# An attention and mixture-of-experts layer on eight cores: loads of k, q and v in a ring, first projections by head pairs, and the softmax sums inverted by log and exp on ScalarE

**Trace summary.** How to read it: one execution, slowest core, us unless ns; L and a number is a source line. 1 busy time by engine, 2 the same in 40 slices (tenths; PEclk the granted TensorE clock), 3 DMA queues, 4 the chain that set the end, 5 groups by cost and what they waited for, 6 DMA issues and landing times.

```text
span 4316.5 us, 45722 instructions; the slowest of 8 cores (4200.9 to 4316.5 us)
## 1 busy us (share of the span) xinstructions
PE 2920.5 (68%) x13873; PEld 1195.4 (28%) x13873; DVE 1610.3 (37%) x2321; ACT 1427.2 (33%) x1842; POOL 616.4 (14%) x591
## 2 busy tenths in 40 slices
PE   1556647577477677758878773799999999887000
PEld 0212212222122222212222222344444444454000
DVE  1566535544443443434242323110111111111999
ACT  0213223244354455546567660111111111122111
POOL 0000000000000000000000001322223221331544
PEclk9788868788788879978888886899999999999555
DMA  8334656758956777952222312755545555785665
GB/s 137 91 68 116 81 102 112 99 132 123 110 128 125 94 168 126 109 128 80 75 82 76 90 38 59 259 189 196 209 165 212 192 184 191 236 279 189 208 204 180
DMA packets 186282, 608.78 MB, mean 141 GB/s; under 512 B 61747, under 2 KB 88996, under 8 KB 156356
## 3 DMA queue, kind: packets, MB, share of 16 engines
q0 software_dynamic: 57744, 335.02, 33.2%
q1 hardware_dynamic: 128308, 270.83, 22.1%
HBM read 568.98 MB, written 179.47 MB: 173 GB/s over the span
## 4 chain that ended last, share of the span: by engine, by line
PE 57%; DVE 21%; issue 7%; DMA 6%; another core or an unknown queue 4%; ACT 3%; SPq 1%; DVEq 0%; ACTq 0%; POOL 0%; POOLq 0%
PE sc L907 13%; PE bank L843 10%; PE bank L922 9%; PE sc L823 8%; PE bank L759 5%; DVE rr_s L1182 5%; DVE rr_s L1181 5%; PE sc L922 3%; PE bank L779 3%; PE bank L768 2%; DVE ym L1401 2%; DMA q_sp<-stg 2%; ACT pr L986 2%; DVE att_s L1186 1%
## 5 line engine op out<-in xcount | busy, mean ns | idle before, releaser
L986 ACT ACTIVATE pr<-sc 128x1024 bf16<-128x1024 f32 (+3 forms) x1152 | 1057.2, 958 | 937.1 <-PE sc L823 922.2
L843 PE MATMUL bank<-pr,vb 128*128 128x512 bf16 (+3 forms) x2304 | 737.5, 401 | 357.2 <-DVE att_s L1186 261.1
L823 PE MATMUL sc<-qb,kb 64*128 64x512 bf16 (+3 forms) x2304 | 471.5, 405 | 332.4 <-DMA qb<-q_sp 182.5
L907 PE MATMUL sc<-xt,w1s 128*128 128x512 bf16 (+1 forms) x2944 | 586.9, 363 | 112.4 <-ACT h_s L1009 84.0
L1009 ACT ACTIVATE h_s<-sc,b1s 128x512 bf16<-128x512 f32 (+1 forms) x368 | 224.4, 622 | 1096.3 <-PE sc L907 887.3
L922 PE MATMUL bank<-w2s,h_s 128*128 128x512 bf16 x1872 | 416.4, 379 | 0.0
L907 PEld LDWEIGHTS sc<-xt,w1s 128*128 128x128 bf16 x2944 | 296.7, 102 | 400.2 <-issue 162.2
L843 PEld LDWEIGHTS bank<-pr,vb 128*128 128x128 bf16 x2304 | 216.1, 107 | 619.4 <-issue 512.0
L823 PEld LDWEIGHTS sc<-qb,kb 64*128 64x128 bf16 x2304 | 118.9, 94 | 848.6 <-issue 846.8
L1372 DVE TENSOR_TENSOR eo<-sc,b2s 128x512 f32<-128x512 f32 x39 | 27.0, 692 | 783.7 <-PE sc L922 783.7
L637 POOL DMA_INDIRECT tok_sp<-tok_id,tok_slot x64 | 62.4, 975 | 1341.8 <-DVE tok_slot L1164 1333.2
(11 more groups left out here) (161 smaller groups left out, 2470.2 us busy)
## 6 DMA issues: line engine op xcount, KB each, us to landing
eo_sp<-eo SPq DMA_DIRECT2D x78, 512.0 KB
w1b<-w1l POOLq DMA_DIRECT2D x16, 2048.0 KB, 26.6
w2b<-w2l POOLq DMA_DIRECT2D x16, 2048.0 KB, 23.0
x<-xr SPq DMA_DIRECT2D x32, 512.0 KB, 4.1
y<-xr SPq DMA_DIRECT2D x32, 512.0 KB, 6.1
y_sp<-y SPq DMA_DIRECT2D x32, 512.0 KB
yl<-y_sp SPq DMA_DIRECT2D x32, 512.0 KB, 4.4
out<-zz SPq DMA_DIRECT2D x32, 512.0 KB, 2.9
```

The lines of the kernel that those rows point to most:

```text
L823: ins = e.matmul(sc2[g % 2][:, hs * T + lo:(hs + 1) * T], kb[b][hs * 64:hs * 64 + 64, kt * 128:(kt + 1) * 128], qb[b][hs * 64:hs * 64 + 64 ...
L843: ins = e.matmul(bank[4 + hs][:, lo:T], vb[b][:, kt * VW + hs * 64:kt * VW + hs * 64 + 128], pr_s[g % 4][:, hs * T + lo:(hs + 1) * T], sta ...
L907: ins = e.matmul(bank[i % 3][:, 0:N], w1s[b][fc // 4][:, dc * 512 + (fc % 4) * 128:dc * 512 + (fc % 4) * 128 + 128], xt[b][:, dc * 512:dc ...
L986: e.activation(pr_s[g % 4].ap().rearrange("p (h t) -> p h t", h=2)[:, :, lo:T], sc2[g % 2].ap().rearrange("p (h t) -> p h t", h=2)[:, :, l ...
```

**Starting point.**

- median of 3 runs: 4356.12 us (4346.57 to 4369.96)
- profiled execution, its own time: 4318.07 us, span 4316.5 us on its slowest core (7)
- cores' spans and mean granted TensorE clock: 4200.9 to 4316.5 us, 0.830 to 0.836
- busy: PE, DVE, ACT, POOL: 2920.5 (68%), 1610.3 (37%), 1427.2 (33%), 616.4 us (14%)
- chain that ended last: PE 57%, DVE 21%, issue 7%, DMA 6%, ACT 3%

**Computes.**

```python
# L0_attn_x: [8, 4096, 1024]; each core has one x: [4096, 1024]
n = layernorm(x)
q, k, v = rope(n @ Wq.T), rope(n @ Wk.T), n @ Wv.T        # 16 heads of 64
scores = einsum('bhqd,bhkd->bhqk', q, k) / sqrt(64)
probs  = softmax(where(causal, scores, -1e9))
x = x + merge_heads(einsum('bhqk,bhkd->bhqd', probs, v)) @ Wo.T
n = layernorm(x)
logits = n @ Wg + bg
topk_vals, topk_idx = top_k(logits, 2)                    # of 8 experts
h  = relu(n @ W1[e] + b1[e]);  eo = h @ W2[e] + b2[e]     # hidden 2048, top 2 experts
y  = sum(eo_of_topk * softmax(topk_vals)) + n
x  = x + gamma * layernorm(y) + beta
```

**Patch.** It has four parts. The first stage computes only k and q of two head pairs and half of v; the other projections of block 0 move into block 0, and those of block 1 are divided between blocks 0 and 1 (and so on, with most of the later blocks unchanged). The weights are loaded in two pieces each, those of the first heads ahead; the first stage waits for the identity alone. k and v lie in a ring of 16 units of 512 keys, which holds eight head pairs of a short block and two of the longest, with four q buffers; each pair is loaded when its stores are planned and the pairs that lay in its place are read. The eight stores of a pair of halves of k or q become one. Where the first pair of the next block is loaded by then (`flow`), its scores are issued beside the last steps of the block before. For the sums, ScalarE takes two logs out of PSUM and one exp with scale -1, VectorE copies the product out of PSUM, and the next pair waits for logs and copies; the multiplication comes a step later from SBUF. The weight casts on GpSimd's queue run in blocks 1 to 6, before in blocks 0 to 5. The change of the plan's weights (`cap`, `share`) is part of it.

```diff
+def projections(c, part):
+
+
+    def kq(P):
+        return [(w, c, P, ab) for w in "kq" for ab in range(2)]
+
+    def v(hf):
+        return [("v", c, tt, hf) for tt in range(4)]
+
+    if part == 0:
+        return [("ln", c, tt) for tt in range(4)] + kq(0) + v(0)
+    if part == 1:
+        return kq(1) + v(1)
+    return kq(2) + kq(3)
+
...
-        proj += [("q", c, P, ab) for P in range(4) for ab in range(2)]
+
+    b = qc - 1
+    if qc == -1:
+        proj = projections(0, 0)
+    elif qc == 0:
+        proj = projections(0, 1) + projections(0, 2) + projections(1, 0) + projections(1, 1)
+    elif qc == 1:
+        proj = projections(1, 2) + projections(2, 0) + projections(2, 1) + projections(2, 2)
+    elif qc + 1 < NT:
+        proj = projections(qc + 1, 0) + projections(qc + 1, 1) + projections(qc + 1, 2)
+    else:
+        proj = []
     tail = []
     if 0 <= b:
         for r in range(7):
...
+    early = 0.85 if qc >= 2 else 1.0
+    at = [(early * (i + 0.5) / len(proj), 0, x) for i, x in enumerate(proj)]
     at += [((i + 0.5) / len(tail), 1, x) for i, x in enumerate(tail)]
     return [x for _, _, x in sorted(at, key=lambda y: y[:2])]
+
+
+def kv_place(hpg):
+
+
+    u = hpg // 8 + 1
+    if u <= 2:
+        return 2 * (hpg % 8), u
+    if u <= 4:
+        return 4 * (hpg % 4), u
+    return (0 if hpg % 2 == 0 else 16 - u), u
+
+
+def kv_after(hpg):
+
+    a, n = kv_place(hpg)
+    last = hpg - 4
+    for o in range(hpg):
+        b, m = kv_place(o)
+        if a < b + m and b < a + n:
+            last = max(last, o)
+    return last
...
-            cap = [3.0 if i % nk == 0 else (1.0, 0.75, 0.5, 0.25)[max(0, i % nk - 4 * qc)]
-                   for i in range(n_it)]
+            cap = [(1.0, 0.75, 0.5, 0.25)[max(0, i % nk - 4 * qc)] for i in range(n_it)]
+            between = sum(cap) - 8.0
+            at_start = max(1.0, 4.0 * between / total if total > 64 else between / 8.0)
+            for i in range(0, n_it, nk):
+                cap[i] = at_start
+            if qc == 0:
+
+                cap[0] = cap[1] = 18.0 * sum(cap[2:]) / (total - 36.0)
...
-        share = 0.86 if qc >= 1 else 0.95
-        total = sum(UNITS[x[0]][0] * UNITS[x[0]][1] for x in todo)
+        for w in list(stored):
+            stored[w] = -1
+        share = 0.9 if qc >= 1 else 0.97
         scale = total / (share * sum(cap))
...
-        if inside:
-            for hp in range(8):
-                when = hp * nk
-                if hp == 7 and qc + 1 < NT:
-                    stores = [i for i in range(n_it + 1)
-                              for s in on["sp"][i] if s[0] in ("st", "vst")]
-                    when = max([when] + stores)
-                if 8 * qc + hp + 1 < 8 * NT:
-                    put("sp", when, "kv", 8 * qc + hp + 1)
-        if qc == -1:
-            put("sp", n_it, "kv", 0)
-        if 0 <= qc < 6:
-            more = (NCAST * (qc + 1) * (qc + 2)) // 42 - cast
+
+        at = 0
+        while loaded < 8 * NT:
+            c, hp = divmod(loaded, 8)
+            P, hf = heads_ready(hp)
+            ready = [("k", c, P), ("q", c, P), ("v", c, hf)]
+            room, old = divmod(kv_after(loaded), 8)
+            if not all(w in stored for w in ready) or room > qc:
+                break
+            when = max(stored[w] + (1 if c == qc else 3) for w in ready)
+            if room == qc and qc >= 0:
+                when = max(when, (old + 1) * nk)
+            at = max(at, when)
+            if c == qc:
+                assert at <= hp * nk - 3, (c, hp, at, hp * nk)
+            put("sp", at, "kv", loaded)
+            done[("kv", loaded)] = min(at, n_it)
+            loaded += 1
+
+        flow = inside and qc + 1 < NT and all(
+            done.get(("kv", 8 * (qc + 1) + hp), n_it) <= n_it - 6 for hp in range(1))
+        if 1 <= qc < 7:
+            more = (NCAST * (qc * (qc + 3))) // 54 - cast
             for i in range(more):
                 put("pool", (i * n_it) // more, "cast", cast)
                 cast += 1
...
-                        row = (4 * P + i) * 64 + ab * 32
-                        e.dma_start((q_sp if w == "q" else k_sp)[row:row + 32, c * T:(c + 1) * T],
-                                    stg[pn % 2][ab][i * 32:(i + 1) * 32, :],
-                                    ).then_inc(s_st[pn % 2][ab], 16)
+                e.dma_start(
+                    (q_sp if w == "q" else k_sp).rearrange("(r ab) t -> r ab t", ab=2)
+                    [P * 128:(P + 1) * 128, :, c * T:(c + 1) * T],
+                    stg[pn % 2].ap().rearrange("p (ab t) -> p ab t", ab=2),
+                    ).then_inc(s_st[pn % 2], 16)
             elif k == "vst":
...
                 hpg = a[0]
                 qc, hp = divmod(hpg, 8)
-                n = (qc + 1) * T
-                if hp == 0:
-                    for i in range(2):
-                        for ab in range(2):
-                            e.wait_ge(s_st[i][ab], 256 * (qc + 1))
-                        e.wait_ge(s_vst[i], 32 * (qc + 1))
-                if hpg >= 2:
-                    e.wait_ge(s_pv, last_g(hpg - 2) + 1)
-                b = hpg % 2
-                e.dma_start(kb[b][:, 0:n], k_sp[hp * 128:(hp + 1) * 128, 0:n]).then_inc(s_kl[b], 16)
-                e.dma_start(qb[b][:, :], q_sp[hp * 128:(hp + 1) * 128,
-                                              qc * T:(qc + 1) * T]).then_inc(s_kl[b], 16)
-                e.dma_start(vb[b][:, 0:4 * (qc + 1) * VW],
-                            v_sp[hp, :, 0:4 * (qc + 1) * VW]).then_inc(s_vl[b], 16)
+                P, hf = heads_ready(hp)
+                u0, u = kv_place(hpg)
+                old = kv_after(hpg)
+                for i in range(2):
+                    e.wait_ge(s_st[i], 16 * (4 * qc + P + 1))
+                    e.wait_ge(s_vst[i][hf], 32 * (qc + 1))
+                if old >= 0:
+                    e.wait_ge(s_pv, last_g(old) + 1)
+                e.dma_start(kb[:, u0 * T:(u0 + u) * T],
+                            k_sp[hp * 128:(hp + 1) * 128, 0:u * T]).then_inc(s_kv[hpg % 8], 16)
+                e.dma_start(qb[hpg % 4][:, :], q_sp[hp * 128:(hp + 1) * 128, qc * T:(qc + 1) * T],
+                            ).then_inc(s_kv[hpg % 8], 16)
...
     def pool(e):
+        e.dma_start(id_b[:, :], idd).then_inc(s_cb, 16)
+
+        def weight(w, dst, src, lo, hi):
+            e.dma_start(dst.ap().rearrange("p (kc d) -> p kc d", kc=8)[:, :, lo:hi],
+                        src.rearrange("(kc p) d -> p kc d", p=128)[:, :, lo:hi],
+                        ).then_inc(s_w[w][0 if lo == 0 else 1], 16)
+
+        weight("k", wk_s, wkt, 0, 256)
+        weight("q", wq_s, wqt, 0, 256)
+        weight("v", wv_s, wvt, 0, 512)
+        e.dma_start(mk_b[:, :], maskd).then_inc(s_cm, 16)
+        weight("k", wk_s, wkt, 256, 1024)
+        weight("q", wq_s, wqt, 256, 1024)
+        weight("v", wv_s, wvt, 512, 1024)
+        e.dma_start(tri_b[:, :], trid).then_inc(s_cm, 16)
+        weight("o", wo_s, wot, 0, 1024)
         e.memset(zero[:, :], 0).then_inc(s_zset, 1)
-        e.dma_start(id_b[:, :], idd).then_inc(s_cb, 16)
-        for w, dst, src in (("k", wk_s, wkt), ("v", wv_s, wvt), ("q", wq_s, wqt)):
-            e.dma_start(dst.ap().rearrange("p (kc d) -> p kc d", kc=8),
-                        src.rearrange("(kc p) d -> p kc d", p=128)).then_inc(s_w[w], 16)
-        e.dma_start(tri_b[:, :], trid).then_inc(s_cb, 16)
-        e.dma_start(mk_b[:, :], maskd).then_inc(s_cb, 16)
...
             lo = 128 * max(0, kt - 4 * qc)
-            b = hpg % 2
+            k0 = kv_place(hpg)[0] * T + kt * 128
             if kt == 0:
-                e.wait_ge(s_kl[b], 32 * (hpg // 2 + 1))
+                e.wait_ge(s_kv[hpg % 8], 48 * (hpg // 8 + 1))
             if g >= 2:
                 e.wait_ge(s_exp, g - 1)
             for hs in range(2):
                 ins = e.matmul(sc2[g % 2][:, hs * T + lo:(hs + 1) * T],
-                               kb[b][hs * 64:hs * 64 + 64, kt * 128:(kt + 1) * 128],
-                               qb[b][hs * 64:hs * 64 + 64, lo:T], start=True, stop=True,
+                               kb[hs * 64:hs * 64 + 64, k0:k0 + 128],
+                               qb[hpg % 4][hs * 64:hs * 64 + 64, lo:T], start=True, stop=True,
                                tile_position=(hs * 64, 0))
...
                 if kt == 0 and hpg > 0:
-                    e.wait_ge(s_nrm, 2 * (hpg - 1) + hs + 1)
+                    e.wait_ge(s_cpa, 2 * (hpg - 1) + hs + 1)
+                    e.wait_ge(s_lns, 2 * (hpg - 1) + hs + 1)
                 ins = e.matmul(bank[4 + hs][:, lo:T],
-                               vb[b][:, kt * VW + hs * 64:kt * VW + hs * 64 + 128],
...
-        e.wait_ge(s_const, 16 * 5)
-        e.wait_ge(s_cb, 16 * 3)
+        e.wait_ge(s_cb, 16)
...
-            if inside:
+            if inside and not (qc > 0 and PLAN[qc - 1][2]):
                 scores(qc, 0, 0)
                 scores(qc, 0, 1)
             for i in range(n_it + 1):
```

(185 more changed lines are left out.)

36 lines of the change are left out of this document (14 added, 22 removed).

**Predicted.** TensorE was taken to set the attention phase's pace, idling at pair and block borders. Gains of 200 + 160 + 60 + 50 less 70 made 400 us, so 3956 us, range 3860 to 4090.

**Outcome.** The changed kernel takes 4086.6 us in the median of its runs (3981.2 to 4196.67) against 4368.12 us for the kernel before, timed beside it (4346.57 to 4622.59). The change makes the kernel 8.0% faster, about 350 us. Core 0 of the kernel before is put beside the rows after; its waits are within 16 us of those of core 7 in the earlier trace rows.

A forecast was written before the change was run, and what follows sets the result against it.

The forecast's parts named there:

- The reciprocals at the ends of the head pairs: Attention phase, pair ends: values matmul waited 261.1 us behind two reciprocals; logs and copies instead, 200 us gained.
- load collisions: Early loads meeting the weight casts on DMA; with the extra ScalarE work, 70 us taken off the gain.
- the 60 us held back for what would stay: Pair ends: 60 us of the values matmul's 261 us wait expected to remain.
- more side work at a pair's start: Pair starts: more side work was to cover most of the 1.4 us of logs and copies.
- The added ScalarE work: Two logs and an exp per pair, 115 us over 64 pairs, hurting late blocks; 70 us off, with early loads.
- The clock: TensorE's granted clock: less idling may shorten the matmuls themselves, 50 us gained.
- The start: First 90 us, TensorE busy 2.79 us: one small transfer, fewer projections and weight bytes ahead, 60 us gained.
- The loads at the block borders: Eight block starts: scores waited 182.5 us for q and k; early loads and scores across borders leave 20, 160 gained.

**Why the time fell by 8%, inside the forecast range, with two terms wrong.**

The main cause is that the softmax sums no longer hold the two PSUM banks of the product. The kernel before with this part alone took 4058.74 us, a ratio of 0.9314; the whole change has 0.9199; the whole change without it 1.0207, slower than before. The forecast of 3956 us lies 131 us below the median of 4086.6, within its range of 3860 to 4090, but only just; its gain of 400 us stands against about 350 by the ratio. That the number is near is partly luck, as its sum hides two errors of opposite sign.

- The reciprocals at the ends of the head pairs. The forecast had 200 us of the 261.1 us that the product waited for VectorE, less 70 for ScalarE's added work and for load collisions, and 50 for the clock apart. The part alone brought about 300 us, the clock's some 70 included, where these terms give 180. The wait all but vanished (254.5 to 9.1 us on core 0), since ScalarE's logs of 593 and 588 ns and VectorE's two copies of 689 ns run side by side under side work. So the 60 us held back for what would stay were mis-sized. The forecast also counted on more side work at a pair's start to cover the copies. The plan has less there in the middle blocks (in block 4 four or five pieces, before six to nine), and that was enough.
- The added ScalarE work was feared for the late blocks and costs less than it saves. With the new inversion alone in the kernel before, the scores' wait for the exp grew from 150.2 to 213.0 us in the mean of the cores. But with the inversion put back on VectorE behind early copies, so that ScalarE had none of it, the changed kernel was slower, 0.9441, not faster. Here too the early release is the larger part: with one reciprocal in place of two it takes the ratio from 1.0207 to 0.9441.
- The clock. Forecast 50 us, because TensorE idles less. The granted clock rose from 0.81 to 0.86 between 100 and 2250 us of core 7 with the new inversion alone, and a matmul from 226 to 217 ns, about 70 us. In the whole change the same 7628 matmuls up to the last exp kept core 0's TensorE busy for 1664.2 us in place of 1733.0, 69 us less. This step was right and somewhat low.
- The start. Forecast 60 us. The first exp starts at 85.2 us in place of 152.4 us on core 0, 67 us earlier. Part of the work of that stage now lies in block 0, which takes 138 us where it takes 121 in the kernel before with the new inversion alone. That leaves about 50 us, so this step was about right.
- The loads at the block borders. Forecast 160 of 182.5 us. This is the step that failed. Start and borders together were to bring 220 us, and all that the change adds to the new inversion brought about 50 (0.9314 to 0.9199, with intervals that overlap), about as much as the start alone. The wait for k, q and v itself fell by only 55 us (198.0 to 143.2 us on core 0; in the mean of the cores 197.7 to 121.8), and the scores' wait for the exp grew by 193 us (159.3 to 352.5 us). The row said for which transfer TensorE stood, and the forecast took it for a cost of that load's late issue. A weight cast, a transfer of 2048 KB, starts at the top of most blocks, and loads issued beside one that took 42.3 us took 39 to 41. With k and q loaded ahead, the x load behind them takes that delay: VectorE waited 115.8 us for x, before 22.6, and ScalarE 83.7 us for stores of v, before 19.6. TensorE's waits for the exp of over 5 us that end right behind one of these sum to 105 us for x and 59 us for v, 164 of the 352.5; before, there was one, of 9.6 us.
- The casts are part of that, and not all. Leaving out 28 of the 32 took 182 us off the changed kernel's attention phase in the mean of the cores (121 to 235) and 117 us off the one before (96 to 133), so they explain some 65 us of the missing gain. The waits for stores of v are another matter: between 100 and 400 us of core 0 they are 54.6 us in the changed kernel and 53.3 us with four casts. Moving the casts back to their old blocks brought no gain that can be measured (0.9346, 0.9166 to 0.9525). The change also stores v in halves, four tiles of one half in a row, so that between the store of a tile and the next use of its buffer lies one group instead of two, which fits the longer waits for these stores and was not tested. Nor was tried how the rest of the loss divides between this, the x loads behind a border that no longer stalls, and the plan's weights; with the reciprocals put back, the hold at the ends of the pairs grew to 334.0 us. That part stays open.

**What to carry to other kernels.**

Ask first what holds the accumulators between two groups, and copy them out before any slow arithmetic on them: with the division left on VectorE that was already worth 7.7% here. Read a wait for a transfer at a border together with what else is on the DMA engines at that time: if a large transfer makes it slow, loading one tensor earlier can pass the delay to the next tensor, and an in-order engine takes it to work that doesn't need it. Compare such waits on all cores: with the new inversion alone one core waited 144.7 us for q and k and another 250.3, while the mean of the eight, 200.6 us, was that of the kernel before, 197.7.

**What the runs showed of the hardware that was not expected.**

A VectorE reciprocal of fp32 took 3359 ns over 64x512 out of PSUM and 3346 ns over 128x512 in SBUF, so one over all partitions does the work of two. During a cast from fp32 to bf16 of 2048 KB, loads of 384 to 576 KB from another queue took 39 to 41 us, nearly the cast's own 42.3 us, while the core's DMA engines moved 96 GB/s between 437 and 490 us against a mean of 148 GB/s over the span.
